# Gated linear attention: head-spread queries in full-height score matmuls, and inverse roots on GpSimd

**Profile.** One profiled execution on the slowest core, in us unless ns is written; L12 is line 12 of the kernel. 1 busy time (PEld: TensorE's weight loads), 2 busy tenths in 40 slices (PEclk: granted clock), 3 DMA queues, 4 the chain that ended last, 5 costly groups with the idle time before them and its releaser, 6 DMA issues.

```text
span 1046.4 us, 15133 instructions
## 1 busy us (share of the span) xinstructions
PE 872.8 (83%) x6105; PEld 257.2 (25%) x6105; DVE 702.0 (67%) x861; ACT 766.8 (73%) x882; POOL 62.8 (6%) x72
## 2 busy tenths in 40 slices
PE   5766557369999999999999999999999999976796
PEld 3425436211111111111111111111111111115453
DVE  5667476447757785875777677578677767754676
ACT  2342131179999999999999999999999999980211
POOL 3743022000000000000000000000000000000000
PEclk8975765679999999999999999999999999997899
DMA  7343010052005003101400410240040000020000
GB/s 268 101 111 90 1 52 1 16 94 75 1 15 71 14 1 60 38 1 24 74 2 1 78 20 1 30 69 1 2 83 14 2 1 1 1 61 17 1 0 21
DMA packets 20573, 39.48 MB, mean 38 GB/s; under 512 B 3158, under 2 KB 17624, under 8 KB 18824
## 3 DMA queue, kind: packets, MB, share of 16 engines
q1 hardware_dynamic: 20500, 38.48, 17.2%
HBM read 32.01 MB, written 6.46 MB: 37 GB/s over the span
## 4 chain that ended last, share of the span: by engine, by line
ACT 46%; PE 22%; issue 17%; DVE 10%; DMA 3%; POOL 2%; SPq 0%; DVEq 0%; POOLq 0%; ACTq 0%
ACT prob L541 44%; PE ps L1169 8%; PE ps L1157 4%; DMA k_dram<-shared 2%; DVE prob L708 2%; PE ps L1182 1%; PE ps L1267 1%; PE ps L1246 1%; PE ps L1247 1%; PE ps L1189 1%; POOL shared L418 1%; POOL kbuf L414 1%; PE ps L1046 1%; PE ps L1064 1%; PE ps L1039 1%
## 5 line engine op out<-in xcount | busy, mean ns | idle before, releaser
L541 ACT ACTIVATE prob<-ps 128x1024 f32<-128x1024 f32 x752 | 697.5, 1065 | 30.0 <-PE ps L1157 29.4
L1169 PE MATMUL ps<-prob,vaug 128*9 128x512 f32 x3008 | 394.0, 596 | 0.0
L1157 PE MATMUL ps<-qaug,kbuf 64*128 64x512 bf16 x1632 | 290.6, 387 | 59.6 <-ACT prob L541 34.6
L1157 PEld LDWEIGHTS ps<-qaug,kbuf 64*128 64x128 bf16 x1632 | 69.1, 93 | 462.7 <-ACT prob L541 396.2
L843 DVE TENSOR_SCALAR ebits<-ps 128x1024 int32<-128x1024 f32 x64 | 78.4, 1225 | 120.4 <-PE ps L1157 120.4
L850 DVE SCALAR_TENSOR_TENSOR epoly<-state 128x1024 f32<-128x1024 f32 x64 | 78.2, 1222 | 13.4 <-PE ps L1169 13.4
L853 DVE SCALAR_TENSOR_TENSOR epoly<-epoly,ebits 128x1024 f32<-128x1024 f32 x64 | 78.4, 1225 | 2.2
L851 DVE SCALAR_TENSOR_TENSOR epoly<-epoly,state 128x1024 f32<-128x1024 f32 x64 | 78.4, 1225 | 2.2
L852 DVE SCALAR_TENSOR_TENSOR epoly<-epoly,state 128x1024 f32<-128x1024 f32 x64 | 78.4, 1225 | 2.2
L1169 PEld LDWEIGHTS ps<-prob,vaug 128*9 128x9 f32 x3008 | 44.7, 88 | 114.0 <-issue 90.3
L425 POOL TENSOR_TENSOR rs<-rs,minus_half 128x4 f32<-128x4 f32 x2 | 2.0, 1017 | 873.3 <-DVE rs L651 873.3
(11 more groups left out here) (191 smaller groups left out, 611.1 us busy)
## 6 DMA issues: line engine op xcount, KB each, us to landing
kbuf<-k_dram SPq DMA_DIRECT2D x96, 204.0 KB
k_dram<-shared SPq DMA_DIRECT2D x17, 288.0 KB, 2.3
qaug<-q_dram SPq DMA_DIRECT2D x24, 64.0 KB
kbuf<-in_c_krows SPq DMA_DIRECT2D x8, 165.8 KB
kbuf<-in_ctxT SPq DMA_DIRECT2D x1, 960.0 KB, 8.2
kbuf<-in_ctxT SPq DMA_DIRECT2D x1, 898.0 KB, 10.1
kbuf<-in_ctxT SPq DMA_DIRECT2D x1, 768.0 KB, 7.5
q_dram<-qp SPq DMA_DIRECT2D x2, 384.0 KB, 2.5
```

Source lines behind the costliest of these rows:

```text
L541: act.activation(prob[:, i % RING, 2 * a:2 * a + 2, :], ps[:, 2 * (n % 3):2 * (n % 3) + 2, :], ACT.Exp, scale=1.0 / LOG2).then_inc(s("act_ ...
L1157: ins = mm(ps[:, 2 * (n % 3) + i, :], kbuf[half(i), u % 2, a, t * P:t * P + P], qaug[half(i), 2 * u + a, :], start=True, stop=True)
L1169: ins = mm(ps[32 * h:32 * h + DH + 1, 6 + u % 2, :], vaug[:, t, u % NHG * HG + h, :], mine, start=first, stop=last, skip_group_check=True)
```

**Timings so far.**

| what | value |
|---|---|
| median of 3 runs | 1052.19 us (1048.18 to 1052.58) |
| the profiled execution's own time | 1048.18 us, span 1046.4 us |
| busy: TensorE / VectorE / ScalarE / GpSimd | 872.8 / 702.0 / 766.8 / 62.8 us |
| granted TensorE clock, 70 to 75 us, 75 to 80 us, 80 to 100 us | 1.00, 0.65, 0.50 |
| granted TensorE clock, 100 to 105 us, 105 to 110 us | 0.62, 1.00 |
| granted TensorE clock, 155 to 175 us | 0.50 |

**Reference program.**

```python
def _gla_scan(q, k, v, gk):
    def step(S, inp):
        q_t, k_t, v_t, g_t = inp
        S = S * jnp.exp(g_t)[..., None] + k_t[..., None] * v_t[..., None, :]
        o_t = jnp.einsum('bhk,bhkv->bhv', q_t, S)
        return (S, o_t)
...
o = _gla_scan(q, k, v, gk)
rms = o * jax.lax.rsqrt(jnp.mean(o * o, axis=-1, keepdims=True) + EPS)
o = rms * g_norm_w * (g * jax.nn.sigmoid(g))
return o @ Wo
...
x = _layernorm(x + gated_attention(x))
x = _layernorm(x + cross_attention(x, ctx))
x = _layernorm(x + experts(x))
```

**Patch.** It spreads each level's queries over a zeroed buffer `qx`, so that head h's 32 rows stand in columns of their own; one matmul over all 128 rows then gives the scores of four heads of a chunk. ScalarE makes the spread copies, GpSimd zeroes `qx` once per block. A level's scores take two PSUM banks instead of four, and `a_sc` is ordered chunk first. The gate product moves behind the first selection. All inverse roots are GpSimd's power; ScalarE's Ln and Exp pair goes.

```diff
--- before.py
+++ after.py
@@ -123,7 +123,7 @@
         k_l = carve(2, TB)
         carve = arena(probs)
 
-        a_sc = carve(GH * NC, P)
+        a_sc = carve(NC * GH, P)
         v_g, gw, og = (carve(NC, 256) for _ in range(3))
         ktok = carve(NC, P)
         qsq = ktok[:, 0:2, :].rearrange("p c n -> p (c n)").bitcast(BF16)
@@ -132,6 +132,8 @@
         ogT = carve(2, TB)
         kd, qd = carve(TB), carve(TB)
         kvtmp = carve(NC, 256)
+
+        qx = sums_area[:, 0:2 * GH * (TB // 2)].rearrange("p (l h t) -> p l h t", l=2, h=GH)
 
         carve = arena(shared[:, :])
         kp = carve(KP, 3 * KC, dt=BF16)
@@ -421,11 +423,17 @@
             link(pool.memset(minus_half[:, :], -0.5))
 
             def rsqrt(n, width):
-                pool.wait_ge(s("y_var"), n)
+                pool.wait_ge(s("rs_in"), n)
                 pool.tensor_tensor(rs[:, 1, 0:width], rs[:, 0, 0:width], minus_half[:, :].broadcast_to([P, width]),
-                                   ALU.pow).then_inc(s("y_rs"), 1)
+                                   ALU.pow).then_inc(s("rs_out"), 1)
 
             for b in range(NB):
+                if b == 0:
+                    pool.wait_ge(s("kn_ps"), NG)
+                    pool.wait_ge(s("centre"), 1)
+                else:
+                    pool.wait_ge(s("wo_ps"), b)
+                pool.memset(qx[:, :, :, :], 0.0).then_inc(s("qx_zero"), 1)
                 for lv in range(LEVELS):
                     m = 1 << lv
                     pv = pre[:, :].rearrange("p (n two m) -> p n two m", two=2, m=m)
@@ -440,10 +448,12 @@
                 pool.wait_ge(s("vg_free"), b + 1)
                 gw4 = gw.rearrange("p c (h v) -> p (c h) v", v=DV)
                 pool.tensor_tensor(gw4, gw4, rep(gnw[:, :], 1, NC * GH), ALU.mult).then_inc(s("gw"), 1)
-
-
-            for n in range(NB):
-                rsqrt(n + 1, NC)
+                rsqrt(2 * b + 1, GH * NC)
+                rsqrt(2 * b + 2, NC)
+
+
+            for n in range(2 * NB):
+                rsqrt(2 * NB + n + 1, NC)
 
 
         @block.scalar
@@ -455,11 +465,6 @@
                 order[0] += 1
                 ins.then_inc(s("act_order"), 1)
                 act.wait_ge(s("act_order"), order[0])
-
-            def rsqrt(n, width):
-                act.wait_ge(s("rs_in"), n)
-                link(act.activation(rs[:, 1, 0:width], rs[:, 0, 0:width], ACT.Ln))
-                act.activation(rs[:, 1, 0:width], rs[:, 1, 0:width], ACT.Exp, scale=-0.5).then_inc(s("rs_out"), 1)
 
             act.wait_ge(s("centre"), 1)
             for c in range(NG):
@@ -500,8 +505,21 @@
                     act.activation(e1, sv[:, :, 0, :], ACT.Exp, scale=1.0 / 16)
                     act.activation(e2, pv[:, :, 1, :], ACT.Exp, scale=1.0 / 16).then_inc(s("lvl_exp"), 1)
 
+                def spread(lv):
+
+                    n = b * LEVELS + lv
+                    act.wait_ge(s("lvl_kq"), n + 1)
+                    if n >= 2:
+                        act.wait_ge(s("lvl_ps"), n - 1)
+                    for h in range(GH):
+                        r = slice(DK * h, DK * h + DK)
+                        ins = act.activation(qx[r, lv % 2, h, :], q_l[r, lv % 2, :], ACT.Copy)
+                    ins.then_inc(s("lvl_qx"), 1)
+
                 decays(0)
                 decays(1)
+                act.wait_ge(s("qx_zero"), b + 1)
+                spread(0)
 
                 act.wait_ge(s("vg_ps"), b + 1)
                 if b:
@@ -510,18 +528,18 @@
                 act.activation(v_g, ps[:, 4:8, 0:256], ACT.Copy).then_inc(s("v_sb"), 1)
                 for lv in range(2, LEVELS):
                     decays(lv)
+                    spread(lv - 1)
                 act.wait_ge(s("lvl_upd"), (b + 1) * LEVELS)
                 act.activation(z1[:, :], suf[:, :], ACT.Exp, scale=1.0 / 16)
                 act.activation(z2[:, :], pre[:, :], ACT.Exp, scale=1.0 / 16)
                 act.activation(dec[:, :], pre[:, P - 1:TB:P], ACT.Exp, scale=1.0 / 16)\
                    .then_inc(s("fin_exp"), 1)
+                spread(LEVELS - 1)
                 act.preload_act_table_set("natural_log_exp_and_others")
                 act.wait_ge(s("o_ps"), b + 1)
                 act.activation(sq, ps[:, 4:8, 0:256], ACT.Square).then_inc(s("o_sq"), 1)
-                rsqrt(2 * b + 1, GH * NC)
                 act.wait_ge(s("ogT_ps"), b + 1)
                 act.activation(ogT, ps[:, 0:2, :], ACT.Copy).then_inc(s("ogT_sb"), 1)
-                rsqrt(2 * b + 2, NC)
                 act.wait_ge(s("x1T_ps"), b + 1)
                 act.activation(x1T[:, :], ps[:, 3, :], ACT.Copy).then_inc(s("x1T_sb"), 1)
 
@@ -542,7 +560,6 @@
                                    ACT.Exp, scale=1.0 / LOG2).then_inc(s("act_exp"), 1)
 
             for b in range(NB):
-                rsqrt(2 * NB + b + 1, NC)
                 act.wait_ge(s("x2T_ps"), b + 1)
                 act.activation(x2T[:, b, :], ps[:, 2 + b, :], ACT.Copy).then_inc(s("x2T_sb"), 1)
             for b in range(NB):
@@ -644,14 +661,14 @@
                     dve.bn_stats(st6[:, c, :], ln_r[:, c, :])
                 link(dve.bn_stats(st6[:, NC - 1, :], ln_r[:, NC - 1, :]))
 
-            def norm_root(done="rs_in"):
+            def norm_root():
                 for c in range(NC - 1):
                     dve.bn_aggr(mv[:, c, :], st6[:, c, :])
                 link(dve.bn_aggr(mv[:, NC - 1, :], st6[:, NC - 1, :]))
-                dve.tensor_scalar(rs[:, 0, 0:NC], mv[:, :, 1], 1.0, EPS, ALU.mult, ALU.add).then_inc(s(done), 1)
-
-            def norm_apply(b, idx, done, root="rs_out"):
-                dve.wait_ge(s(root), idx)
+                dve.tensor_scalar(rs[:, 0, 0:NC], mv[:, :, 1], 1.0, EPS, ALU.mult, ALU.add).then_inc(s("rs_in"), 1)
+
+            def norm_apply(b, idx, done):
+                dve.wait_ge(s("rs_out"), idx)
                 for c in range(NC):
                     ins = dve.tensor_scalar(x1[:, NC * b + c, :], ln_r[:, c, :], mv[:, c, 0:1], rs[:, 1, c:c + 1],
                                             ALU.subtract, ALU.mult)
@@ -700,9 +717,9 @@
                 def select(lv):
                     m = 1 << lv
                     dve.wait_ge(s("lvl_ps"), b * LEVELS + lv + 1)
+                    bank = 2 * (lv % 2)
                     tgt = a_sc.rearrange("p k (n two m) -> p k n two m", two=2, m=m)[:, :, :, 1, :]
-                    src = ps[:, 4 * (lv % 2):4 * (lv % 2) + 4, :]\
-                        .rearrange("p h (c l n m) -> p (h c) l n m", c=NC, l=2, m=m)[:, :, 0]
+                    src = ps[:, bank:bank + 2, :].rearrange("p b (k n m) -> p (b k) n m", n=P // 2 // m, m=m)
                     msk = rep(lmask[:, lv, 0:P // 2].bitcast(U16), 1, NC * GH)\
                         .rearrange("p k (n m) -> p k n m", m=m)
                     link(dve.copy_predicated(tgt, msk, src))
@@ -711,17 +728,20 @@
                 decayed(0)
 
                 dve.wait_ge(s("diag_ps"), b + 1)
-                link(dve.tensor_tensor(a_sc, ps[:, 0:4, :].rearrange("p h (c t) -> p (h c) t", c=NC),
-                                       rep(eye[:, :], 1, GH * NC), ALU.mult))
+                link(dve.tensor_tensor(a_sc.rearrange("p (c h) t -> p h c t", c=NC),
+                                       ps[:, 0:4, :].rearrange("p h (c t) -> p h c t", c=NC),
+                                       rep(rep(eye[:, :], 1, NC), 1, GH), ALU.mult))
                 dve.sem_inc(s("a_diag"), 1)
                 decayed(1)
-                dve.wait_ge(s("v_sb"), b + 1)
-                dve.scalar_tensor_tensor(gw, gw, 1.0, ps[:, 4:8, 256:512], ALU.add, ALU.mult)\
-                   .then_inc(s("vg_free"), 1)
                 for lv in range(LEVELS):
                     select(lv)
                     if lv + 2 < LEVELS:
                         decayed(lv + 2)
+                    if lv == 0:
+
+                        dve.wait_ge(s("v_sb"), b + 1)
+                        dve.scalar_tensor_tensor(gw, gw, 1.0, ps[:, 4:8, 256:512], ALU.add, ALU.mult)\
+                           .then_inc(s("vg_free"), 1)
                 dve.wait_ge(s("fin_exp"), b + 1)
                 dve.tensor_tensor(kd, k_t[:, :], z1[:, :], ALU.mult)
                 dve.tensor_tensor(qd, q_t[:, :], z2[:, :], ALU.mult).then_inc(s("qkd"), 1)
@@ -931,13 +951,11 @@
                         add_experts(0)
                         norm_stats()
                     elif b and p == 2:
-                        norm_root("y_var")
+                        norm_root()
                     elif b and p == 3:
-                        norm_apply(0, 1, "y_ready", "y_rs")
+                        norm_apply(0, 3 * NB + 1, "y_ready")
             add_experts(1)
-            norm_stats()
-            norm_root("y_var")
-            norm_apply(1, NB, "y_ready", "y_rs")
+            layer_norm(1, 3 * NB + 2, "y_ready")
 
 
         @block.tensor
@@ -1009,7 +1027,7 @@
                     for c in range(NC):
                         for h in range(GH):
```

(15 more changed lines are left out.)

**Effect.** Slower: a run takes 2.5% more time than it did.

The changed kernel takes 1075.94 us in the median (1074.36 to 1081.08) against 1050.57 us for the kernel before: 2.51% slower, ratio 1.0251 with a 95% interval of 1.0207 to 1.0294, or +25.4 us.

| milestone (start, us) | before | after | added since the line above |
|---|---|---|---|
| first matmul of block 0 | 62.94 | 62.79 | -0.2 |
| gate log of block 0 on VectorE | 69.98 | 70.98 | +1.2 |
| last selection of block 0 | 96.21 | 106.70 | +9.5 |
| gate log of block 1 | 143.83 | 159.14 | +4.8 |
| last selection of block 1 | 169.85 | 195.03 | +9.9 |

What follows compares the result with a forecast made beforehand. It took a chain of waits between engines, none full, to bound the gated attention, with VectorE pacing its levels before. 1052 + 8 (levels) + 2.4 (roots) gave about 1061 us, allowing for noise in the before; range 1053 to 1071.

Steps and rivals of the forecast that it cites:

- That the levels would slow down, and by which terms: Gated-attention levels: copies (1.4 us) and scores (3.4 us low clock, 1.9 full) enter the loop; two levels 7.6 us against 5.2.
- a walk through seven levels: Per block's seven levels: last select ends some 8 us later at the low clock, 3 us later at the full one.
- The 3.4: Score matmuls of a level, four of 128 rows by 256 columns: 3.4 us at the low clock.
- I take +4 per block, +8 together: Level loss over two gated-attention blocks, set below the low-clock 8 us because denser matmuls should lift the clock part-time.
- The 3 us given for a block at the full clock: Seven levels of a block: last select ends 3 us later if the clock is full.
- Key-value matmuls behind the levels shorter by up to 1.5 us: Key-value matmuls after the levels: a clock lifted by denser matmuls should shorten them by up to 1.5 us.
- Inverse roots, +2.4: Four norm roots on the chain: 0.42 us ScalarE becomes 1.02 us GpSimd, +0.6 each; fifth and sixth hide behind a gate product.
- Zeroing "while GpSimd is idle": Zeroing of the spread-query buffer: claimed to run while GpSimd is idle; no time added for it.
- The strongest way to the other side: Clock full through levels, aggregation and projections, select faster from contiguous PSUM: time falls to 1046 us; faster given 0.12.

**Why the prediction was wrong: right loop, half its price.**

**Main cause.** The changed kernel is 25.4 us slower (1075.94 against 1050.57 us). About 17.4 us of it is the score levels: with only the inverse roots put back on ScalarE the kernel still took 1069.05 us against 1051.69. Another 6.9 us are the inverse roots on GpSimd (1075.94 to 1069.05 us); the last 1.1 us is the difference between the two medians of the kernel before. In the levels, VectorE used to set the pace, with a selection every 2.6 us. The change puts four ScalarE copies (1.68 us together) and longer score matmuls (2.0 to 3.8 us for a level against 1.4 to 2.0) into the loop from products to scores to selection. With both in it the loop is longer than VectorE's own work, and VectorE waited 21.3 us for scores over 14 selections instead of 1.8. Copies alone, added to the old kernel, cost 8.1 us; the wide matmuls with the moved gate product, without copies, 4.6 us; both together 17.4. The surplus of the pair, 4.7 us, goes with three things that the traces show: each change alone partly fits the slack of the double-buffered loop; with the copies in between, the wide matmuls lost the full clock (0.75 to 0.78 through the levels, where without copies they had 1.00); and a GpSimd product fell on VectorE's products for longer. No run separates the three.

**That the levels would slow down, and by which terms: right, with both terms a little small.** The prediction said that copies and wide matmuls enter the loop, with 1.4 and 1.9 to 3.4 us, and that a walk through seven levels gives 8 us per block at the low clock. The copies took 1.68 us, and the scores 3.65 to 3.78 at the low clock. The 3.4 had been read as a low-clock duration from a stretch of the kernel before that was granted 0.58; the same matmuls in its second block, at 0.50, took 3.78. Two levels took 7.5 to 9.3 us, where the prediction had 7.6 at the low clock, and the traces have 9.5 and 9.9 us per block, at a clock that was only in part low.

**"I take +4 per block, +8 together": wrong, and the step that failed most.** The levels cost 17.4 us by the timed medians, 8.7 per block. The forecast halved the walk because denser matmuls should lift the clock. Denser matmuls did lift it where nothing stood between them: with the wide form and no copies the clock was 1.00 from the second level on. With the copies, TensorE stood idle for 2.1 to 3.8 us ahead of three of block 0's score groups (levels 2, 3 and 5; without the copies 0.6 to 2.5 us ahead of each), and the clock went up and down: 0.51 in the first level's scores, 1.00 in the second's, 0.76 in the third's and 0.52 in the fourth's, where they took 3.75 us on the chain. The clock of one half of the change was used to discount the other half. The 3 us given for a block at the full clock is also likely too low. With the scores in bf16, 1.0 us for a level against 1.99 for float32 at the full clock, the levels still cost 5.8 us for two blocks (1064.36 - 1051.69 - 6.9). A straight line from there to 17.4 us at 2.99 us for a level gives about 12 us for two blocks at 1.99 us, or 6 per block; that is an estimate, no run had the full clock with copies and float32 scores.

**Key-value matmuls behind the levels shorter by up to 1.5 us: it did not happen.** They took 3.78 us in both blocks, at the low clock, against 3.39 and 3.78 in the kernel before.

**Two things that the walk left out.** In ScalarE's program the last level's copies stood behind three exponentials of the next stage, 1.25 us of the chain in block 0. And GpSimd's gate-weight product, which starts once its own level updates are done, fell on a product of VectorE on the chain: 1.93 us instead of 0.42 in block 0, 2.57 in block 1. In the kernel before, and with either change alone, the longest product beside it took 1.1 us, so up to about 2.5 us of the pair's surplus can lie here. The Trainium skill ("GPSIMD Engine Reference", section "Key points") says that GpSimd shares its SBUF interfaces with VectorE and contends with instructions that have two SBUF inputs or run in a 2-port mode. The trace agrees for these products, which have two SBUF inputs. A run without the collision was not made, so its share of the 17.4 us is an argument from the trace.

**Inverse roots, +2.4: wrong in one term.** The four roots of four columns cost what was said, 1.02 us against 0.42. The two of sixteen columns were said to hide behind the 1.2 us gate product. They took 2.91 us each, and VectorE waited 3.9 us for the two; the forecast had read only the four-column duration. Corrected, 3.9 + 4 x 0.6 = 6.3 us. Putting the roots back took 6.9 us off the changed kernel, the zeroing overlap below among them; moving only the roots in the old kernel cost 6.5 us (1056.26 against 1049.76).

**Zeroing "while GpSimd is idle": wrong for block 1.** It is queued behind the root of the first norm and so ran just as VectorE applied that root: four instructions took 2.37 us instead of 1.12. With the roots back on ScalarE the zeroing came earlier and they took 1.11 again.

**The strongest way to the other side, a select that reads faster from contiguous PSUM: it did not happen.** The selection took 1597 ns in the mean against 1605, and the clock did not stay full through the levels.

**The sum.** The forecast's terms add up to 1052 + 8 + 2.4 = 1062.4 us; it said 1061, allowing for noise in the 1052, and four runs of the kernel before have 1050.57.

**What stays open.** The two traces differ by 4.5 us after the gated attention, of which 1.2 are the two second-norm roots; the profiled execution was itself 4.7 us above the median of its kernel, and no run isolates the rest. The surplus of both changes over the sum of each alone, 17.4 - 8.1 - 4.6 = 4.7 us, is not clear of noise by the timed medians: the three intervals together leave about 6 us either way (an estimate, the root of the sum of the squares of their half widths, 4.5, 3.7 and 1.7 us). The traces point the same way. From the gate log to the last selection the two blocks took 19.1 us more than before with both changes, 10.4 with the copies alone and 4.1 with the wide matmuls alone; but the kernel in which only the roots were moved, its levels untouched, differs by 2.4 us in the same sum. How the surplus divides between slack, clock and the overlap with GpSimd is open.

**What to carry to other kernels.**

In a double-buffered loop that passes from engine to engine, add up one full turn of the dependency (products, copies, matmuls, selection, waits between engines) and compare it with the busiest engine's work for the same two steps: a stage is free only while the turn is the shorter of the two, and two stages that each nearly fit need not fit together. Price small elementwise work on another engine at its real width: a 16-column power is not a 4-column one. When a sum has a clock term, take the clock as a range and don't bank half the gain: here one half of the change lifted the clock and the other half took it away again. Before moving work to an engine with idle time, look where its queue order puts that work and what runs on the neighbour then.

**What the runs showed of the hardware.**

- GpSimd's float32 power with a broadcast exponent took 1.01 us for 128x4 and 2.91 us for 128x16, so 0.16 us for each further column; ScalarE's Ln and Exp took 0.21 to 0.22 us each at both widths.
- A ScalarE copy of 32 partitions by 256 columns took 0.41 us, as long as an exponential of 128 partitions by 256: four copies of a quarter of the partitions cost four times one of all.
- Sixteen float32 matmuls of 32 rows and 64 columns took 1.98 us at a granted clock of 0.50; four of 128 rows and 256 columns took 3.65 to 3.78 us at 0.50 to 0.52 and 1.99 at 1.00. The wide form streams the same number of columns in all (1024). The Trainium skill ("TensorEngine Tiling (Array Packing)", section "Theoretical Speedup") gives up to 4x for a small dimension of 32 or less; here the row-tiled form was 1.8 to 1.9 times as fast as the full-height one, both at the low clock. The change gave that up.
- The same VectorE product of 256 columns took 0.42 us alone and 1.93 to 2.57 us beside a GpSimd product of 1024 columns.
- The same wide float32 score matmuls had a granted clock of 1.00 through the levels when they followed the products directly, and 0.75 to 0.78 when four ScalarE copies stood ahead of each level.
